# Ten fillers in one piece ahead of the bias products, the spectral weights in two packs, and the transform's matrix on ScalarE's queue

## Chip, cores and metric

One Trainium2 chip, eight NeuronCores. Every core runs the same program on one sequence of 512 tokens of 128 numbers; the cores don't talk to each other. The metric is the device time of one execution in microseconds (us), that of the slowest core.

## What is computed

Four layers, each `x = x + layernorm(layer(layernorm(x)))`: a frequency-domain attention, a mixture of experts, a causal attention, and a feed-forward block whose weights are mixed from a router's output. The change touches only the first:

```python
qkv = query @ w_qkv.T + b_qkv                     # 128 features, 16 heads of 8
q_fft, k_fft, v_fft = DFT over tokens, first 64 frequencies, times freq_q, freq_k, freq_v
scores = sum over a head's features of real(q_fft * conj(k_fft))
attn = softmax(scores over the frequencies, the others being zero)
out = real(inverse-like transform of attn * v_fft)
out @ w_out.T + b_out
```

The transform is applied first and the projection after it, as both are linear, so a bias reaches only frequency zero.

## The kernel before

All weights of a core are packed into wide tensors and loaded once. `PACKS` names them: p0 is the transform's matrix `fwd` (512 columns of 4 bytes in each of 128 partitions, 256 KB), p1 the projection `wqkvT`, the filters `fq`, `fk`, `fv`, the block matrix `head_ones` that sums a head's features, and `woutT` (416 KB), p2 the way back. The queue of SyncE (SP) issues x, p0, p1, p2 and so on in this order, without waits, each with a semaphore of its own; ScalarE's queue issues only `bqkv`, the row of biases, and then loads its table of functions.

What runs on each engine is written out by hand, and so is its order. In the first layer:

- VectorE (DVE) waits for x, makes the statistics `st` and `mv` of four tiles (lines 851, 857); GpSimd (POOL) makes the reciprocal root `rstd` in two halves (line 303, semaphore `n_rstd`); DVE makes `xn` in two halves (line 866, `z_xn`).
- TensorE (PE) adds four products with `fwd` in bank 0 (`z_dft`). ScalarE (ACT) copies them out as `xf` (line 393, `z_xf`). TensorE makes the spectra of k, q and v with `wqkvT` in three banks, on top of the bias products.
- The bias products: three products of a bias row with one number, `dc`, so that each writes one column. They need `bqkv` and run ahead of everything else. In the trace a product of 32-bit numbers is shown as two.
- DVE makes `fqk` from fq and fk (line 976), `kw` (979), `qk` (982) and `vw` (984, with fv). TensorE makes the scores with `head_ones`. Then come the softmax, `of`, the product with `woutT`, DVE's copy `pb` (line 995), and the way back with p2.

Everything up to the end of the first layer is one chain from engine to engine, so TensorE has little to do. It is given fillers, called `keep_warm(n, bank)`: n products of a tile `idle` of zeros with itself, 512 columns each, written to a bank that nobody reads. `WARM_SPECTRUM` holds their numbers in this layer, in order: 8 at the start, 4 behind the bias products, 1 behind the wait for the first half of `rstd`, 1 behind the transform, 4 behind the scores, 3 behind the exponentials. TensorE takes its instructions in order, so work that is ready stands behind the fillers ahead of it. All matmuls are recorded on line 501.

The later layers have fillers too. In the third, q and k in 16-bit parts go out to DRAM and come back spread over partitions as Q and K (queue of SP). In the last, `mixer` and `TW1T` make the mixed weights.

Of the kernel before, what the change touches and what calls it, by code (L numbers as in the profile page):

```python
# [19 lines left out]
P = 128  # L20
CORES, S, D = 8, 512, 128
# [3 lines left out]
M = 64  # L25
# [25 lines left out]
OUTPUTS_AFTER = 18  # L51


WARM_SPECTRUM = (8, 4, 1, 1, 4, 3)
WARM_NORMS = ((6, 3, 3, 3, 4), (4,), (6, 3, 3, 3, 4))
WARM_TURN = ((1, 2), (1, 2), (1, 0))
WARM_STACKS = 4
# [7 lines left out]

PACKS = {
    "p0": dict(fwd=T * P),
    "p1": dict(wqkvT=3 * D, fq=M, fk=M, fv=M, head_ones=P, woutT=D),
    "p2": dict(inv=S),
    "p3": dict(gateT=E, ebias=E, needed=E * E, swuT=HID),  # L70
    "p4": dict(wupT=E * HID),
# [39 lines left out]
def build(nc, a, out):  # L111

    with ExitStack() as ctx:
# [3 lines left out]
        def sem(name):  # L117
            return ctx.enter_context(nc.semaphore(name))

        def sems(names):  # L120
            return [sem(n) for n in names.split()]
# [4 lines left out]
        packs, w = {}, {}  # L126
        for pack, parts in PACKS.items():
# [70 lines left out]
        loaded = {p: sem(p + "_loaded") for p in PACKS}  # L198
# [5 lines left out]
        n_var, n_rstd, n_sum, n_settled, n_spread = sems("n_var n_rstd n_sum n_settled n_spread")  # L204
        z_xn, z_dft, z_xf, z_qkv, z_qk, z_score, z_max, z_exp = sems(
            "z_xn z_dft z_xf z_qkv z_qk z_score z_max z_exp")
# [18 lines left out]
        @block.sync  # L225
        def _(sp):
            def load(pack):
                sp.dma_start(packs[pack][:], a[pack]).then_inc(loaded[pack], 16)

            sp.dma_start(x[:], x_dram).then_inc(x_loaded, 16)  # L230
            load("p0")
            load("p1")
            load("p2")
            load("p3")
            load("p4")
            load("p5")
            sp.dma_start(swdT[:], a["swdT"]).then_inc(swdT_loaded, 16)
            load("p6")
            load("p7")
            sp.dma_start(Tb[:], a["Tb"]).then_inc(late_loaded, 16)  # L240
            sp.dma_start(TW1T[:], a["TW1T"]).then_inc(tw_loaded, 16)
            sp.dma_start(TW2T[:], a["TW2T"]).then_inc(tw_loaded, 16)


            sp.wait_ge(ones16_made, 1)
            sp.dma_start(K[KQ:KS].rearrange("o h s -> o (h s)"), ones16[:]).then_inc(a_ones, 16)


            def keep(which, i):
                place = q_dram[i] if which == 0 else k_dram[:, i]  # L250
                sp.dma_start(place.rearrange("d h s -> h d s"), qkp[:, i, which, :]).then_inc(a_kept[which][i], 16)

            def spread_q(g):
                if g == 0:
                    for i in range(PARTS):
                        sp.wait_ge(a_kept[0][i], 16)
                heads = slice(g * HG, (g + 1) * HG)
                sp.dma_start(Q[0:KQ, heads],
                             q_dram[:, :, heads].rearrange("i d h s -> (i d) (h s)").unsqueeze(1)
                             .broadcast_to([PARTS * HD, PARTS, HG * S])).then_inc(a_spread[g], 16)  # L260

            def spread_k(g):
                if g == 0:
                    for j in range(PARTS):
                        sp.wait_ge(a_kept[1][j], 16)
                heads = slice(g * HG, (g + 1) * HG)
                for i in range(PARTS):
                    sp.dma_start(K[i * PARTS * HD:(i + 1) * PARTS * HD, heads],
                                 k_dram[:, :, heads].rearrange("d j h s -> (d j) (h s)")).then_inc(a_spread[g], 16)

            def spread(g):
                spread_q(g)
                spread_k(g)

            for i in range(PARTS):
                for which in range(2):
                    sp.wait_ge(a_part[which], i + 1)
                    keep(which, i)
            spread(0)

            def shift(g):

                sp.wait_ge(a_sh, g + 1)
                sp.dma_start(Q[KQ:KS, g * HG:(g + 1) * HG].rearrange("o h (t s) -> o (h t) s", t=T), shp[:, g, :])\
                    .then_inc(a_shifted[g], 16)

            shift(0)
            for g in range(1, G):
                spread(g)
                shift(g)  # L290

            for n, tiles in enumerate(LAST_PARTS):
                sp.wait_ge(f_x, n + 1)
                sp.dma_start(out_dram[:, tiles], x[:, tiles]).then_inc(x_stored, 16)
            sp.wait_ge(x_stored, 16 * len(LAST_PARTS))
# [92 lines left out]
        @block.scalar  # L388
        def _(act):

            act.dma_start(bqkv[:], a["bqkv"]).then_inc(bqkv_loaded, 16)
            act.wait_ge(z_dft, 1)
            nc.scalar.activation(xf[:], ps[:, 0, 0:P], ACT.Copy).then_inc(z_xf, 1)
# [105 lines left out]
        def _(pe):  # L499
            def mm(o, lhsT, rhs, start=True, stop=True, **kw):  # L500
                return nc.tensor.matmul(o, lhsT, rhs, start=start, stop=stop, **kw)  # L501

            def keep_warm(n, bank=3):

                for _ in range(n):
                    mm(ps[:, bank, :], idle[:, 0:P], idle[:])
# [23 lines left out]
            pe.wait_ge(idle_made, 1)  # L530
            keep_warm(WARM_SPECTRUM[0], 7)
            pe.wait_ge(bqkv_loaded, 16)
            pe.wait_ge(dc_made, 1)
            for i in range(3):
                mm(ps[:, SPECTRA_IN[i], 0:1], bqkv[0:1, i * D:(i + 1) * D], dc[0:1, 0:1], stop=False, skip_group_check=True)
            keep_warm(WARM_SPECTRUM[1], 7)
            pe.wait_ge(n_rstd, 1)
            keep_warm(WARM_SPECTRUM[2], 7)
            pe.wait_ge(loaded["p0"], 16)
            for t in range(T):  # L540
                if t % 2 == 0:
                    pe.wait_ge(z_xn, t // 2 + 1)
                last = mm(ps[:, 0, 0:P], xn[:, t, :], w["fwd"][:, t * P:(t + 1) * P], start=t == 0, stop=t == T - 1)
            last.then_inc(z_dft, 1)
            keep_warm(WARM_SPECTRUM[3], 7)
            pe.wait_ge(loaded["p1"], 16)
            pe.wait_ge(z_xf, 1)
            for i in (1, 0, 2):
# [1 line left out]
                    .then_inc(z_qkv, 1)  # L550
            pe.wait_ge(ident_made, 1)
            mm(ps[:, 3, 0:D], ident[0:1, :], bqkv[0:1, 3 * D:4 * D], stop=False, skip_group_check=True)
            pe.wait_ge(z_qk, 1)
            for i in range(2):
                last = mm(ps[:, 2, 0:M + 1], w["head_ones"], qk[:, i, :], start=i == 0, stop=i == 1)
            last.then_inc(z_score, 1)
            keep_warm(WARM_SPECTRUM[4], 7)
            pe.wait_ge(z_exp, 1)
            keep_warm(WARM_SPECTRUM[5], 7)
            pe.wait_ge(z_of, 1)  # L560
            mm(ps[:, 3, 0:D], of[:].rearrange("p r f -> p (r f)"), w["woutT"], start=False, skip_group_check=True)\
                .then_inc(z_proj, 1)
# [207 lines left out]
            def next_maxima(n):  # L770
                for g, k in [b for _, b in zip(range(n), banks)]:
                    if g and k == SHIFT_TURN:
                        shift_turn(g - 1)
                    max_scores(g, k)
# [71 lines left out]
        def _(dve):  # L846
# [133 lines left out]
            dve.wait_ge(z_qkv, 2)  # L980
            dve.wait_ge(d_step, zeroed)
            nc.vector.tensor_tensor(qk[:, :, 0:M], spectra[0], kw[:], ALU.mult).then_inc(z_qk, 1)
            dve.wait_ge(z_qkv, 3)
            weighed = step.mark(nc.vector.tensor_tensor(vw[:], spectra[2], w["fv"].unsqueeze(1).to_broadcast([P, 2, M]), ALU.mult))
            dve.wait_ge(z_score, 1)
# [246 lines left out]
```

## Time and profile before

| | us |
|---|---|
| runs of the kernel before, lowest and highest | 116.67, 120.54 |
| median of the two | 118.61 |
| the profiled execution's own time | 117.52 |
| its span on the slowest core, core 0 | 115.8 |
| spans of the eight cores | 111.6 to 115.8 |
| TensorE busy on core 0 | 99.0 (86%) |
| DVE, ScalarE, GpSimd busy on core 0 | 73.0, 48.8, 39.1 |

The span goes from the first to the last instruction of a core; the execution's time is 1.7 us longer than the longest span. Busy time of TensorE contains the fillers, so its share says little about work.

### The profile page before, as it was taken

What the parts mean: (1) busy time and instruction counts of PE and PEld (TensorE: products, weight loads), DVE (VectorE), ACT (ScalarE), POOL (GpSimd) and SP (SyncE); (2) the same over time, 40 slices, a digit from 0 to 9 for tenths busy, and PEclk for the clock granted to TensorE, in tenths of its full rate; (3) what the DMA queues carried; (4) which work ended last, traced back from release to release, by engine and by line L of the source; (5) the groups of instructions that cost most, each with busy time, mean ns of one, the idle gap of its engine ahead of it and who ended that gap; (6) DMA issues with size and microseconds to landing.
All of it is one profiled execution on the core that took longest, in us unless ns stands there. A gap on an engine that the chain in (4) does not pass through costs nothing.

```text
span 115.8 us, 1961 instructions; the slowest of 8 cores (111.6 to 115.8 us)
## 1 busy us (share of the span) xinstructions
PE 99.0 (86%) x688; PEld 52.1 (45%) x688; DVE 73.0 (63%) x244; ACT 48.8 (42%) x72; POOL 39.1 (34%) x93
## 2 busy tenths in 40 slices
PE   5959989899998798887499999989997987899930
PEld 2527553548884464242263355334343334553920
DVE  0162469579898729998298677573032892499382
ACT  4000540255790168800197377459696004126200
POOL 2079518740015504300026125225263386100080
PEclk9976999999999999999999999999999999999995
DMA  1999999997000006347711501600000000000003
GB/s 34 221 297 309 311 338 340 345 342 270 2 0 6 0 3 169 103 96 149 143 27 57 149 0 28 185 0 4 0 0 6 0 0 0 0 0 0 0 0 91
DMA packets 4448, 11.65 MB, mean 101 GB/s; under 512 B 677, under 2 KB 2710, under 8 KB 4183
## 3 DMA queue, kind: packets, MB, share of 16 engines
q1 hardware_dynamic: 4437, 11.53, 34.2%
q8 instruction: 5, 0.08, 0.3%
q14 instruction: 4, 0.03, 0.1%
q10 hardware_dynamic: 2, 0.00, 0.0%
HBM read 10.45 MB, written 1.05 MB: 99 GB/s over the span
## 4 chain that ended last, share of the span: by engine, by line
PE 54%; DVE 18%; DMA 11%; POOL 5%; ACT 4%; issue 4%; SPq 2%; DVEq 0%; ACTq 0%; POOLq 0%
PE banks L501 50%; DMA K<-k_parts 5%; DMA x<-in_x 4%; POOL rstd L303 3%; DVE st L851 3%; DVE mx L1086 2%; DMA q_parts<-qkp 2%; ACT probs L462 2%; PE banks L604 2%; PE banks L764 1%; DVE u L1024 1%; PE banks L523 1%; DVE mv L857 1%; DVE xn L866 1%; DVE prod L903 1%
## 5 line engine op out<-in xcount | busy, mean ns | idle before, releaser
L1086 DVE TENSOR_REDUCE mx<-banks 128x1 f32<-128x384 f32 (+3 forms) x44 | 25.8, 636 | 7.9 <-PE banks L501 7.6
L462 ACT ACTIVATE probs<-banks 128x1024 f32<-128x1024 f32 x20 | 20.1, 1024 | 14.9 <-PE banks L501 14.7
L501 PE MATMUL banks<-idle 128*128 128x512 bf16 x76 | 21.5, 407 | 3.0 <-POOL rstd L303 1.3
L373 POOL TENSOR_SCALAR_AFFINE_SELECT probs<-probs 128x256 f32<-128x256 f32 (+1 forms) x28 | 11.8, 441 | 28.9 <-ACT probs L462 28.7
L501 PE MATMUL banks<-k_in_group,q_in_place 128*128 128x256 bf16 (+3 forms) x64 | 16.2, 301 | 1.8 <-DVE mx L1086 1.1
L501 PE MATMUL banks<-Q,K 73*128 73x384 bf16 (+2 forms) x64 | 14.2, 301 | 2.1 <-DMA K<-k_parts 2.1
L501 PEld LDWEIGHTS banks<-idle 128*128 128x128 bf16 x76 | 7.1, 104 | 13.4 <-POOL rstd L303 3.4
L501 PE MATMUL banks<-probs,V 128*32 128x512 f32 (+3 forms) x128 | 11.6, 444 | 0.6 <-POOL probs L373 0.6
L501 PE MATMUL banks<-causal,ident 128*128 128x128 bf16 (+1 forms) x52 | 11.5, 230 | 0.0
L310 POOL TENSOR_TENSOR ve<-mv,eps 128x2 f32<-128x2 f32 (+1 forms) x9 | 1.8, 195 | 28.6 <-DVE mv L857 28.6
L501 PE MATMUL banks<-xT,p 128*128 128x256 f32 (+2 forms) x24 | 9.5, 512 | 1.2 <-ACT xT L482 0.8
L501 PEld LDWEIGHTS banks<-Q,K 73*128 73x128 bf16 x64 | 5.2, 97 | 10.7 <-issue 6.4
L330 POOL TENSOR_SCALAR x<-x,shift_of 128x128 f32<-128x128 f32 x12 | 7.3, 629 | 7.0 <-DVE mx L1086 5.1
L501 PEld LDWEIGHTS banks<-k_in_group,q_in_place 128*128 128x128 bf16 x64 | 5.6, 97 | 7.7 <-issue 3.2
L1024 DVE SCALAR_TENSOR_TENSOR u<-banks,gate 128x704 bf16<-128x704 f32 x8 | 6.8, 885 | 0.5 <-PE banks L501 0.3
L422 ACT ACTIVATE hid<-banks 128x640 bf16<-128x640 bf16 (+1 forms) x8 | 5.8, 757 | 2.2 <-PE banks L604 2.1
L303 POOL TENSOR_TENSOR rstd<-vx,minus_half 128x2 f32<-128x2 f32 x8 | 5.7, 715 | 2.2 <-DVE vx L922 2.1
L303 POOL TENSOR_TENSOR rstd<-ve,minus_half 128x2 f32<-128x2 f32 (+1 forms) x9 | 6.2, 691 | 0.7
L1125 DVE SCALAR_TENSOR_TENSOR p<-TW2T,gates,p 128x256 f32<-128x256 f32 x16 | 6.4, 475 | 0.0
L501 PEld LDWEIGHTS banks<-xT,p 128*128 128x128 f32 (+1 forms) x24 | 3.8, 183 | 5.2 <-issue 2.4
L1096 DVE COPY p<-banks 128x512 f32<-128x512 f32 (+1 forms) x4 | 2.1, 553 | 6.3 <-PE banks L501 6.3
L501 PEld LDWEIGHTS banks<-causal,ident 128*128 128x128 bf16 x52 | 5.1, 98 | 1.6
(135 smaller groups left out, 139.0 us busy)
## 6 DMA issues: line engine op xcount, KB each, us to landing
TW1T<-in_TW1T SPq DMA_DIRECT2D x1, 2048.0 KB, 16.8
TW2T<-in_TW2T SPq DMA_DIRECT2D x1, 2048.0 KB, 22.7
p<-in_p SPq DMA_DIRECT2D x2, 704.0 KB, 9.7
Q<-q_parts SPq DMA_DIRECT2D x4, 288.0 KB
K<-k_parts SPq DMA_DIRECT2D x12, 96.0 KB
p<-in_p SPq DMA_DIRECT2D x1, 731.5 KB, 12.1
p<-in_p SPq DMA_DIRECT2D x2, 256.0 KB, 5.8
p<-in_p SPq DMA_DIRECT2D x1, 416.0 KB, 5.7
```

The lines of the kernel that those rows point to most:

```text
L303: nc.gpsimd.tensor_tensor(o[:, tiles], source[:, tiles], minus_half[:, tiles], ALU.pow).then_inc(n_rstd, 1)
L330: last = nc.gpsimd.tensor_scalar(x[:, t, :], x[:, t, :], shift_of[:, t:t + 1], None, ALU.subtract)
L373: last = nc.gpsimd.affine_select(out=diagonals, in_=diagonals, pattern=[[0, diagonals.shape[1]], [1, P]], base=0, channel_multiplier=-1, c ...
L422: nc.scalar.activation(hid[:, t % 2, first:end, :], ps[:, 4 + half, :].bitcast(BF16)[:, 0:(end - first) * P].rearrange("p (c s) -> p c s", ...
L462: nc.scalar.activation(probs[:, g % 2, 2 * j:2 * j + 2, :], ps[:, bank:bank + 2, :], ACT.Exp, scale=SCALE)\
L501: return nc.tensor.matmul(o, lhsT, rhs, start=start, stop=stop, **kw)
L604: last = nc.tensor.transpose(ps[:, 4 + half, :].bitcast(BF16)[:, (c - first) * P:(c - first + 1) * P], u[:, t % 2, c * P:(c + 1) * P], ide ...
L851: return step.mark(nc.vector.bn_stats(out=st[:, t, :], in_=rows(t)))
L1024: nc.vector.scalar_tensor_tensor(out=o, in0=ps[:, 2 * half:2 * half + 2, 0:PAIR].rearrange("p k (e n) -> p k e n", e=2), scalar=0.0, in1=g ...
L1086: nc.vector.tensor_reduce(out=mx[:, first:first + heads, t], in_=scores, op=ALU.max, axis=AX_X)\
L1096: nc.vector.tensor_copy(oT[:, g % 2, queries], ps[:, 6, queries]).then_inc(a_ot, 1)
L1125: added = nc.vector.scalar_tensor_tensor(out=mW2[:, cols], in0=TW2T[:, expert, cols], scalar=gates[:, expert:expert + 1], in1=before[:, cols],
```

## The change

Four edits. The fillers and bias products: `WARM_SPECTRUM` loses its second number, and there are 10 fillers, the bias products, the wait for `rstd`, and 1 filler, where there were 8, the bias products, 4, the wait, and 1. p1 is cut in two packs, p1 with `wqkvT`, fq and fk (256 KB) and p1b with fv, `head_ones` and `woutT` (160 KB), with a wait of its own on TensorE ahead of the scores and on DVE ahead of `vw`. ScalarE's queue issues p0 ahead of `bqkv`, and SP no longer does. The numbers of the later fillers of this layer (1, 4, 3) stay and only move up one index.

```diff
-WARM_SPECTRUM = (8, 4, 1, 1, 4, 3)
+WARM_SPECTRUM = (10, 1, 1, 4, 3)
 ...
-    "p1": dict(wqkvT=3 * D, fq=M, fk=M, fv=M, head_ones=P, woutT=D),
+    "p1": dict(wqkvT=3 * D, fq=M, fk=M),
+    "p1b": dict(fv=M, head_ones=P, woutT=D),
 ...
             sp.dma_start(x[:], x_dram).then_inc(x_loaded, 16)
-            load("p0")
             load("p1")
+            load("p1b")
             load("p2")
 ...
         def _(act):
 
+            act.dma_start(packs["p0"][:], a["p0"]).then_inc(loaded["p0"], 16)
             act.dma_start(bqkv[:], a["bqkv"]).then_inc(bqkv_loaded, 16)
 ...
+            pe.wait_ge(n_rstd, 1)
             keep_warm(WARM_SPECTRUM[1], 7)
-            pe.wait_ge(n_rstd, 1)
-            keep_warm(WARM_SPECTRUM[2], 7)
             pe.wait_ge(loaded["p0"], 16)
 ...
             mm(ps[:, 3, 0:D], ident[0:1, :], bqkv[0:1, 3 * D:4 * D], stop=False, skip_group_check=True)
+            pe.wait_ge(loaded["p1b"], 16)
             pe.wait_ge(z_qk, 1)
 ...
             nc.vector.tensor_tensor(qk[:, :, 0:M], spectra[0], kw[:], ALU.mult).then_inc(z_qk, 1)
+            dve.wait_ge(loaded["p1b"], 16)
             dve.wait_ge(z_qkv, 3)
```

On TensorE, at the start of the program, the kernel before has:

```order
L498 UNCONDITIONAL_BRANCH [waits barrier_Pool_Activation_PE_DVE_SP_release]
L501 MATMUL banks<-idle 128x512 [waits idle_made]
L501 MATMUL banks<-idle 128x512 x7
L501 MATMUL banks<-dc,bqkv 128x1 [waits dc_made,bqkv_loaded]
L501 MATMUL banks<-dc,bqkv 128x1 x2
L501 MATMUL banks<-idle 128x512 x4
L501 MATMUL banks<-idle 128x512 [waits n_rstd]
L501 MATMUL banks<-p0,xn 128x128 [waits z_xn,p0_loaded]
```

and the changed kernel, whose matmuls are recorded on line 503:

```order
L500 UNCONDITIONAL_BRANCH [waits barrier_Pool_Activation_PE_DVE_SP_release]
L503 MATMUL banks<-idle 128x512 [waits idle_made]
L503 MATMUL banks<-idle 128x512 x9
L503 MATMUL banks<-dc,bqkv 128x1 [waits dc_made,bqkv_loaded]
L503 MATMUL banks<-dc,bqkv 128x1 x2
L503 MATMUL banks<-idle 128x512 [waits n_rstd]
L503 MATMUL banks<-p0,xn 128x128 [waits z_xn,p0_loaded]
```

Two of the four fillers between the bias products and the wait for `n_rstd` are now ahead of the bias products, and two are gone. On SP's queue the loads stand in this order before:

```order
L230 DMA x<-in_x 128x4x128
L228 DMA p0<-in_p0 128x512
L228 DMA p1<-in_p1 128x832
L228 DMA p2<-in_p2 128x512
L228 DMA p3<-in_p3 128x256
```

and now:

```order
L231 DMA x<-in_x 128x4x128
L229 DMA p1<-in_p1 128x512
L229 DMA p1b<-in_p1b 128x320
L229 DMA p2<-in_p2 128x512
L229 DMA p3<-in_p3 128x256
```

p0 has gone from SP's queue, p1 stands right behind x, and p2 has as many loads ahead of it as before. ScalarE's queue begins with two loads now:

```order
L392 DMA p0<-in_p0 128x512
L393 DMA bqkv<-in_bqkv 1x512
L395 ACT_TABLE_LOAD
L395 ACTIVATE xf<-banks 128x128
L397 ACTIVATE fexp,fsum<-banks,fmax 128x65
```

The load of p0 is ahead of bqkv and of the table load; the rest of ScalarE's order is as it was.

## Rows read from the trace of the kernel before

**Rows 1.** Spans and mean granted TensorE clock of the cores.

```profile
core 0: 115.8 us, clock 0.974
core 1: 115.5 us, clock 0.985
```

**Rows 2.** Timeline, core 6: start us, us, engine line, out<-in xcount [idle <-releaser].

```profile
3.80 0.68 DVE L851 BATCH_NORM_STATS2 st<-x 128x6 f32<-128x128 f32 x3 [2.60 <-DMA x<-in_x]
12.62 0.29 DVE L995 COPY pb<-banks 128x128 f32<-128x128 f32 x1 [0.58 <-PE banks L501]
...
1.24 3.56 PE L501 MATMUL banks<-idle 128*128 128x512 bf16 x8 [1.24 <-DVE idle L971]
4.73 0.82 PE L501 MATMUL banks<-dc,bqkv 1*128 1x1 f32 x6
5.49 1.25 PE L501 MATMUL banks<-idle 128*128 128x512 bf16 x5
7.38 0.71 PE L501 MATMUL banks<-p,xn 128*128 128x128 f32 x4 [0.17 <-DVE xn L866]
8.62 0.94 PE L501 MATMUL banks<-xf,p 128*128 128x128 f32 x6 [0.31 <-DMA p<-in_p]
9.89 0.66 PE L501 MATMUL banks<-qk,p 128*128 128x65 f32 x4
...
8.13 0.28 ACT L393 ACTIVATE xf<-banks 128x128 f32<-128x128 f32 x1 [5.51 <-PE banks L501]
```

**Rows 3.** Timeline, core 1, same stretch.

```profile
3.75 0.68 DVE L851 BATCH_NORM_STATS2 st<-x 128x6 f32<-128x128 f32 x3 [2.55 <-DMA x<-in_x]
5.74 0.60 DVE L866 TENSOR_SCALAR xn<-x,mv,rstd 128x128 f32<-128x128 f32 x2 [0.70 <-POOL rstd L303]
9.24 0.23 DVE L976 TENSOR_TENSOR fqk<-p 128x64 f32<-128x64 f32 x1 [1.96 <-DMA p<-in_p]
14.59 0.29 DVE L995 COPY pb<-banks 128x128 f32<-128x128 f32 x1 [0.58 <-PE banks L501]
...
4.76 1.44 PE L501 MATMUL banks<-dc,bqkv 1*128 1x1 f32 x6
6.13 2.31 PE L501 MATMUL banks<-idle 128*128 128x512 bf16 x5
8.24 1.91 PE L501 MATMUL banks<-p,xn 128*128 128x128 f32 x8
```

**Rows 4.** Timeline, core 4: DVE's copy pb.

```profile
13.15 0.29 DVE L995 COPY pb<-banks 128x128 f32<-128x128 f32 x1 [0.58 <-PE banks L501]
```

**Rows 5.** Timeline, core 0, same stretch.

```profile
5.42 0.68 DVE L851 BATCH_NORM_STATS2 st<-x 128x6 f32<-128x128 f32 x3 [4.23 <-DMA x<-in_x]
7.43 0.61 PE L501 MATMUL banks<-idle 128*128 128x512 bf16 x1 [1.27 <-POOL rstd L303]
10.27 0.28 ACT L393 ACTIVATE xf<-banks 128x128 f32<-128x128 f32 x1 [7.65 <-PE banks L501]
```

**Rows 6.** Timelines: first Q,K product of core 0; TW1T products of cores 1 and 6.

```profile
56.63 0.38 PE L501 MATMUL banks<-Q,K 73*128 73x512 bf16 x1 [2.10 <-DMA K<-k_parts]
98.41 3.31 PE L501 MATMUL banks<-TW1T,mixer 128*32 128x512 f32 x16
96.19 1.93 PE L501 MATMUL banks<-TW1T,mixer 128*32 128x512 f32 x16
```

**Rows 7.** Timeline, core 0: the first issues of SP's queue.

```profile
0.79 0.44 SPq L230 DMA_DIRECT2D x<-in_x  x1
1.29 2.88 SPq L228 DMA_DIRECT2D p<-in_p  x6
```

**Rows 8.** Page, part 2: GB/s of core 0 in 40 slices of 2.9 us.

```profile
GB/s 34 221 297 309 311 338 340 345 342 270 2 0 6 0 3 169 103 96 149 143 27 57 149 0 28 185 0 4 0 0 6 0 0 0 0 0 0 0 0 91
```

**Rows 9.** Windows, core 1 then core 0: busy time by engine, PEclk, DMA share, GB/s.

```profile
0.00:3.70 3.70, 2.46 (x6) 0.88 (x7) 0.28 (x2) 1.28 (x1) 0.71 (x9) 1.00 0.47 125
2.00:3.00 1.00, 1.00 (x4) 0.37 (x3) 0.00 (x0) 0.62 (x1) 0.00 (x0) 1.00 0.55 116
```

More of the change, by code:

```diff
@@ L544, in _ @@
             last.then_inc(z_dft, 1)
-            keep_warm(WARM_SPECTRUM[3], 7)
+            keep_warm(WARM_SPECTRUM[2], 7)
             pe.wait_ge(loaded["p1"], 16)
@@ L556, in _ @@
             last.then_inc(z_score, 1)
+            keep_warm(WARM_SPECTRUM[3], 7)
+            pe.wait_ge(z_exp, 1)
             keep_warm(WARM_SPECTRUM[4], 7)
-            pe.wait_ge(z_exp, 1)
-            keep_warm(WARM_SPECTRUM[5], 7)
             pe.wait_ge(z_of, 1)
```

## Prediction

> **What bounds the kernel now.** I read the cores' spans first: 111.6 to 115.8 us, core 0 and core 1 the slowest and only 0.3 us apart [rows 1]. All cores run the same program, so what sets the time is what the slowest has lost against the fastest, core 6. Then I read the start of cores 0, 1 and 6 in the timelines, because the change touches only the first 15 us.
>
> On core 6, x lands at 3.80 (DVE's first statistics), TensorE makes the last products with xn at 7.38, after a wait for DVE's second half, and ends the transform in time for ScalarE's copy xf at 8.13, the products of the spectra start at 8.62 after a wait of 0.31 us for a pack, and DVE's copy pb is at 12.62 [rows 2]. The reader is to see that TensorE is never late there: the five fillers before xn take 1.25 us, and xn is waited for behind them. The path is x landing, then 4.33 us to xf, then 0.49 to the products, then 4.00 to pb.
>
> On core 1, x lands at 3.75, as early, and xn's first half is ready at the same time (DVE starts it at 5.74), but pb is at 14.59 [rows 3]. TensorE never left the lower of its two levels (1.2 GHz): its five fillers take 2.31 us where core 6 needs 1.25, the bias products 1.44 against 0.82, xn's products 1.91 in one piece. (The granted clock column reads 1.00 in this stretch on both cores, so the durations are the evidence here.) The fillers stand in front of work that is ready from 6.3 on and hold it until 8.24. Cores 2 and 7 show the same two numbers (8.24 and 14.59), while cores 3, 4 and 5 are like core 6, with pb at 13.15 on core 4 and earlier on the others [rows 4]: three cores of eight lose 2 us here.
>
> On core 0, x lands only at 5.42. TensorE did reach 2.4 GHz (bias products 0.82 us), idled 1.27 us and fell back to half; but its filler at 7.43 ends before xn's first half is there at about 8.0, so TensorE is not in the way. Core 0 is late by its x, and by some 0.54 us of half clock in the transform (xf 4.85 us after x, not 4.33) [rows 5].
>
> Two later draws make up the rest: the wait for K through DRAM (core 0 idles 2.10 us, cores 1 and 6 show no such wait) and the clock in the last stage (3.31 us on core 1 for the TW1T products that take 1.93 on core 6) [rows 6]. The change touches neither.
>
> **Removed and moved: fillers and bias products.** Before, 8 fillers, bias products, 4, then 1 behind the reciprocal root, then xn. Now 10, bias products, 1 behind the root, xn. Two fillers go and two move ahead. On a core like core 1, with nothing else changed, ten fillers at 0.42 each (five from 6.13 to 8.24 [rows 3]) end at 5.6, the bias products at about 7.05, one filler at 7.5, and xn starts there instead of 8.24: at least 2 x 0.42 = 0.85 us less even if the clock never rises. But the clock should rise: core 6 was at the upper level by its bias products at 4.73, at the end of 3.5 us of fillers in one piece [rows 2]; core 1 was not yet there at 4.76, and did not get there in the 5.5 us after it, 1.44 of them products of one column. Ten in a piece give a core that is not yet there 0.85 us more before these come. Then xn goes when it is ready, and core 1 follows core 6's path: 3.75 + 4.33 + 0.49 + 4.00 = 12.57 against 14.59, a gain of 2.0 us, which I take for these three cores, with 0.85 as the lower bound. For cores like 6 it is zero: the filler they lose was in front of nothing. For core 0 it is zero too, or a loss: TensorE is empty earlier before the same late x and falls to half clock as it does now.
>
> What is the gain worth in the kernel's time? Core 1 ends 0.3 us before core 0. If the draws fell again just like this, the slowest core would still be core 0, gain 0. If the slowest is a core of core 1's kind (three of eight, and such a core ends last whenever it also draws the wait for K or the last clock drop), it is 2.0. Drawing start, K wait and last stage for eight cores at random from the eight cores' rows, a median of the slowest comes out 0.7 us lower. I take **-1.0**, the middle of 0 and 2.0 and near that draw.
>
> **Moved: p0 to ScalarE's queue.** Before, SP issues x at 0.79 and p0 at 1.29, about 0.5 us an issue [rows 7]. Now p0 (256 KB) is issued on the other queue as early as x (256 KB), and bqkv and the table load behind it come 0.5 us later. The table is needed at 8.13, bqkv now behind ten fillers at 5.1 or later instead of 4.7; both are covered. p1 moves up one place on SP. The cost is x: it sets the path on every core once TensorE doesn't. Loads run at 297 to 345 GB/s once they run [rows 8], so 256 KB is 0.76 to 0.88 us. If p0 shares from the first packet, x lands up to 0.9 later; but already now core 1 has moved 125 x 3.7 = 460 KB when x lands at 3.7 [rows 9], so p0 already competes for a part. Bounds: 0 and +0.9. I take **+0.4**, the middle.
>
> The rule that speaks against the edit is in the Trainium skill, "DMA: Bandwidth & Descriptors", on queues and arbitration: each DMA engine takes turns between the queues that have work, packet by packet; and its main page, "Trainium Kernel Development and Optimization", Key Constraints, says that issuing from several engines only saves the sequencer's issue time. By that, x would pay the whole 0.9; by my reading of the rows it pays half. The trace of before has no two big loads on different queues at once, so it can't decide.
>
> **Two packs.** p1 shrinks from 416 to 256 KB, so what the products of the spectra wait for has 160 KB less in front of it, about 0.5 us at 311 GB/s [rows 8]. On core 6 the wait for p1 was 0.31, so it is 0 now, gain up to 0.3 on on-time cores; on core 1 p1 landed only at 9.24 (DVE's fqk waited 1.96) [rows 3] and would hold the faster TensorE at 9.2, so without this split its gain would be 1.4, not 2.0. p1b has as many bytes ahead of it as p1 had and lands at about 8.6 to 9.2 (the waits for p1 on cores 6 and 1 [rows 2, 3]); head_ones is needed 1.27 us after the products start (8.62 to 9.89 on core 6) so at 9.6 to 9.9, and fv on DVE no earlier than kw, 0.6 after their start. Two waits are added; behind DVE's wait stands only vw, behind TensorE's the scores. Cover 0.4 us or more on TensorE; if it is gone the price is what p1b is late, under 0.5. Cost 0. SP issues as many loads before p2 as before, so nothing behind is later.
>
> **Sum.** The profiled execution took 117.52 us (span 115.8 and 1.7 around it); -1.0 + 0.4 + 0 = -0.6, that is **116.9 us**. It lies between the two runs shown (116.67 and 120.54, median 118.61); the profiled one is nearer to the lower, and I go by it.
>
> **Rivals.**
> 1. x pays in full. p0 beside x costs 0.9 us on all cores, and the slowest is again a core whose x is late, as core 0: nothing gained, 117.5 + 0.9 = 118.4 us, slower. It decides from the point at which x's delay is larger than what TensorE gives back. For it: core 0's x was already 1.6 us later than the others', while its core moved only 116 GB/s from 2 to 3 us [rows 9]. Against it: part of the competition is there already.
> 2. Full gain: a core of core 1's kind was the one that mattered, and x pays nothing: 117.5 - 2.0 = 115.5 us. For it: three of eight cores lose these 2 us.
> 3. The clock falls instead. With four fillers fewer between the bias products and xn, TensorE does less from 5.5 to 8 us on the cores that are fast now, and falls to half as core 0 did after its 1.27 us of idle: 0.54 us on xf, and up to 0.5 more if the products of the spectra run at half too, on top of the 0.4 for x: 117.5 - 1.0 + 0.4 + 1.0 = 117.9 us. Against it: core 6 has a gap of this kind before xn's second half and kept its clock.
> 4. It does nothing: the slowest core is made by K's wait and the last stage, which stand as they are, and x's delay is 0 to 0.2: 117.5 us.
>
> **How the numbers follow.** Forecast (-0.6, own range 116.3 to 117.4): 0.42. Rival 1: 0.20; rival 2: 0.15; rival 3: 0.11; rival 4: 0.12. A difference of 2% is 2.35 us, about what a measurement of this kernel can tell from no change. Only the full gain with a luckier draw of the later parts passes it downward: 0.12. Upward, rival 1 or 3 with an unlucky draw: 0.07. Within: 0.81. The range runs from 115.2 (rival 2 and a little) to 118.6 (rival 1 and a little).
>
> **What would show it.** In the changed profile: on every core TensorE's xn products should start within 0.2 us of DVE's first half, and pb within 8.9 us of x's landing; no core with xn's products of 1.9 us and an on-time x. x's first statistics at 4.1 to 4.4 in the middle of the cores (before 3.9); at 4.8 rival 1 is right, at 3.9 no cost. The products of the spectra should not wait for p1, nor the scores for p1b. If pb's spread over the cores stays 2 us, or fillers before xn are still at half clock with xn waiting, the step on the unbroken piece is wrong. The prediction fails as a whole if the slowest core loses its time at another place than before.

## Result and profile after

The changed kernel takes 120.57 us (median of 11 runs, 119.31 to 122.14), the kernel before beside it 117.42 (median of 10): a ratio of 1.025, 95% interval 1.0195 to 1.0305. It is slower by 3 us, where the forecast was 116.9 and the range ended at 118.6. The interval's lower end lies just under 2%, so the direction is sure and a full 2% is not quite. The profiled execution took 120.54. The ratios in this document leave out executions more than 1.5% above the fastest of their kernel, which for a kernel whose x is late on cores drawn anew each time takes out ordinary ones too (four of the six of `e2_p0_act`), so for such kernels the medians are compared as well.

The spans of its cores, where before core 0 with 115.8 and core 1 with 115.5 were the slowest [rows 1]:

```profile
core 0: 118.1 us, clock 0.954
core 1: 112.2 us, clock 0.999
core 2: 115.8 us, clock 1.000
core 3: 115.4 us, clock 0.985
core 4: 113.2 us, clock 0.998
core 5: 118.6 us, clock 0.955
core 6: 118.8 us, clock 0.988
core 7: 114.9 us, clock 0.981
```

Three cores, 0, 5 and 6, are at 118 or more, and core 1 is at 112.2: the loss isn't on every core. Timeline of core 5, whose rows answer to [rows 2, 3 and 5]; first DVE, then TensorE, ScalarE's queue (ACTq) and SP's queue:

```profile
7.92 0.68 DVE L853 BATCH_NORM_STATS2 st<-x 128x6 f32<-128x128 f32 x3 [6.72 <-DMA x<-in_x]
19.73 0.29 DVE L998 COPY pb<-banks 128x128 f32<-128x128 f32 x1 [1.68 <-PE banks L503]
...
1.24 4.45 PE L503 MATMUL banks<-idle 128*128 128x512 bf16 x10 [1.24 <-DVE idle L973]
5.77 0.82 PE L503 MATMUL banks<-dc,bqkv 1*128 1x1 f32 x6
9.92 0.61 PE L503 MATMUL banks<-idle 128*128 128x512 bf16 x1 [3.32 <-POOL rstd L304]
10.65 2.07 PE L503 MATMUL banks<-p,xn 128*128 128x128 f32 x8
13.18 1.62 PE L503 MATMUL banks<-xf,p 128*128 128x128 f32 x6
15.45 1.12 PE L503 MATMUL banks<-qk,p1b 128*128 128x65 f32 x4
...
0.79 0.43 ACTq L392 DMA_DIRECT2D p<-in_p  x1
...
0.79 0.44 SPq L231 DMA_DIRECT2D x<-in_x  x1
```

x is used first at 7.92, where core 5 had it at 3.98 before. TensorE was warm (its bias products take 0.82), then it waits 3.32 us for `rstd`, which waits for x. Behind that wait its single filler takes 0.61, the products of the spectra 1.62 and the scores 1.12, where core 6 needed 0.94 and 0.66 [rows 2]. pb comes at 19.73. Core 1, which got x at 4.51:

```profile
4.51 0.68 DVE L853 BATCH_NORM_STATS2 st<-x 128x6 f32<-128x128 f32 x3 [3.31 <-DMA x<-in_x]
13.28 0.29 DVE L998 COPY pb<-banks 128x128 f32<-128x128 f32 x1 [0.58 <-PE banks L503]
...
5.62 1.10 PE L503 MATMUL banks<-dc,bqkv 1*128 1x1 f32 x6
7.24 0.68 PE L503 MATMUL banks<-p,xn 128*128 128x128 f32 x4 [0.20 <-DVE xn L868]
9.25 0.91 PE L503 MATMUL banks<-xf,p 128*128 128x128 f32 x6 [0.24 <-ACT xf L395]
```

That is the path that I forecast: xn's products wait 0.20 for DVE, the spectra wait for xf and no longer for p1 [rows 2], and pb is 8.77 behind x. The windows of core 5 (start:end, us, then busy time of PE, PEld, DVE, ACT and POOL, PEclk, DMA share, GB/s) show the granted clock:

```profile
6.00:9.00 3.00, 0.60 (x6) 0.51 (x5) 1.05 (x7) 0.00 (x0) 0.11 (x1) 1.00 0.92 274
9.00:12.00 3.00, 1.96 (x7) 1.49 (x8) 1.63 (x7) 0.00 (x0) 2.76 (x9) 0.50 0.99 319
18.00:21.00 3.00, 2.52 (x13) 1.68 (x12) 0.46 (x3) 1.80 (x2) 0.00 (x0) 0.79 1.00 346
```

TensorE is busy 0.60 of 3 us from 6 to 9, has 0.50 (the level of 1.2 GHz) from 9 on, and comes back to 2.4 GHz only between 18 and 21. The column doesn't show this on every core: on core 6 it reads 1.00 all along, while the products of the spectra and the scores take 1.62 and 1.11 us as on core 5. So here too the durations are the evidence.

All cores, start of the first statistics (x has landed) and of the copy pb, in us:

| core | 0 | 1 | 2 | 3 | 4 | 5 | 6 | 7 |
|---|---|---|---|---|---|---|---|---|
| x, before | 5.42 | 3.75 | 3.97 | 3.89 | 4.44 | 3.98 | 3.80 | 3.74 |
| x, after | 7.52 | 4.51 | 7.18 | 4.88 | 4.99 | 7.92 | 7.78 | 5.18 |
| pb, before | 14.67 | 14.59 | 14.59 | 12.61 | 13.15 | 12.84 | 12.62 | 14.59 |
| pb, after | 19.18 | 13.28 | 16.93 | 13.66 | 14.37 | 19.73 | 19.89 | 14.97 |

Where the 3.0 us are: on the slowest core of each, pb moved from 14.67 to 19.89, 5.2 later. From pb to the end the slowest core took 101.1 before (115.8 - 14.67) and 98.9 now (118.8 - 19.89). The 2.2 between them is the stretch from pb to the first Q,K product: 41.96 before on core 0, 2.10 of it the wait for K [rows 6], and 39.76 now on core 6, which doesn't wait for K:

```profile
19.89 0.29 DVE L998 COPY pb<-banks 128x128 f32<-128x128 f32 x1 [1.97 <-PE banks L503]
59.65 0.38 PE L503 MATMUL banks<-Q,K 73*128 73x512 bf16 x1
```

5.2 - 2.2 = 3.0, the difference of the spans. Core 6's own 7.3 us of late pb (12.62 to 19.89) are 4.0 of late x and 3.3 more behind it (pb 12.11 behind x, 8.82 before).

### The profile page after: what moved, and what is told of

Read it like the earlier page. It is cut to its first block, busy times and chain, and to the rows that moved or that the text cites. A ratio compares the mean times of both kernels' runs of the same rounds, so it can differ in the third digit from the quotient of the medians.

```text
span 118.8 us, 1960 instructions; the slowest of 8 cores (112.2 to 118.8 us)
## 1 busy us (share of the span) xinstructions
PE 102.7 (86%) x686; PEld 54.8 (46%) x686; DVE 73.2 (62%) x244; ACT 48.8 (41%) x72; POOL 38.9 (33%) x93
## 4 chain that ended last, share of the span: by engine, by line
PE 57%; DVE 24%; DMA 6%; POOL 4%; ACT 3%; issue 3%; DVEq 0%; ACTq 0%; POOLq 0%
PE banks L503 53%; DVE mx L1089 9%; DMA x<-in_x 6%; POOL rstd L304 3%; DVE st L853 3%; ACT probs L464 2%; PE banks L606 2%; PE banks L766 1%; DVE u L1027 1%; PE banks L525 1%; DVE mv L859 1%; DVE xn L868 1%; DVE prod L905 1%; DVE x L896 1%; ACT xT L484 1%
## 5 line engine op out<-in xcount | busy, mean ns | idle before, releaser
L503 PE MATMUL banks<-idle 128*128 128x512 bf16 x74 | 23.1, 444 | 4.5 <-POOL rstd L304 2.7
```

## Experiments

Ratios are to the kernel before on the same chip, with the 95% interval. "x at" is the start of the first statistics. The kernel before had medians of 116.8 to 117.1 on these chips. A trace is one execution, so its eight cores are eight draws, and its own time is named where it is far from the median.

**The parts one by one.** First the fillers alone, then p0's move alone, the packs alone, and the change without p0's move.

`e1_fillers`, the kernel before with

```diff
-WARM_SPECTRUM = (8, 4, 1, 1, 4, 3)
+WARM_SPECTRUM = (10, 0, 1, 1, 4, 3)
```

> Only the fillers change: ten in one piece, bias products, one. Theory Q (the queue: p0 on ScalarE's queue makes x land late, and the fallen clock follows from that): this alone is not slower, 116 to 117.5 us, x's first statistics between 3.7 and 4.5 us on most cores as before, xn products start within 0.2 us of xn. Theory F (the missing fillers between bias products and xn let TensorE's clock fall): this alone is slower, 119 to 121 us, with x on time and the transform's products at 2.07 us on several cores.

116.63 us, ratio 0.9918 [0.9873, 0.9962]. x at 3.73 to 4.30, as before. Core 0:

```profile
3.73 0.68 DVE L851 BATCH_NORM_STATS2 st<-x 128x6 f32<-128x128 f32 x3 [2.54 <-DMA x<-in_x]
5.62 1.44 PE L501 MATMUL banks<-dc,bqkv 1*128 1x1 f32 x6
7.39 1.92 PE L501 MATMUL banks<-p,xn 128*128 128x128 f32 x8
```

TensorE is at the lower level after ten fillers too, on cores 0, 2 and 4, and xn's products start at 7.39, where they started at 8.24 [rows 3]: 0.85 us, and no warmer. Of this 0.4 to 0.6 reaches pb, which is at 14.00, 14.03 and 14.17 on these cores (14.59 on core 1 before), because the products of the spectra now take 1.18 to 1.35 instead of 0.91. The other five have pb at 12.57 to 12.88, save core 7 at 14.08, where the products of xn and of the spectra took 2.07 and 1.46. By the ratio the edit alone makes the kernel faster by 0.8%; the medians, 116.63 beside 116.81, differ by 0.2 us.

`e2_p0_act`, the kernel before with

```diff
             sp.dma_start(x[:], x_dram).then_inc(x_loaded, 16)
-            load("p0")
...
         def _(act):
+            act.dma_start(packs["p0"][:], a["p0"]).then_inc(loaded["p0"], 16)
             act.dma_start(bqkv[:], a["bqkv"]).then_inc(bqkv_loaded, 16)
```

> Only p0 moves to ScalarE's queue ahead of bqkv. Theory Q: slower by 2 to 3 us, 119.5 to 120.5 us, x's first statistics at 4.5 to 8 us. Theory F: about the time of before, 117 to 118 us, with x late by under 1 us.

Median 119.62 us beside 116.81, which is 1.024; the ratio is 1.0129 [1.0045, 1.0213]. x at 4.60 to 4.88 on four cores and at 6.47, 7.35, 8.35 and 7.35 on cores 1, 2, 5 and 7. Core 2:

```profile
7.35 0.68 DVE L851 BATCH_NORM_STATS2 st<-x 128x6 f32<-128x128 f32 x3 [6.16 <-DMA x<-in_x]
19.21 0.29 DVE L995 COPY pb<-banks 128x128 f32<-128x128 f32 x1 [1.73 <-PE banks L501]
```

The whole picture of the changed kernel is there, late x and 11.86 us from x to pb, by this edit alone. (One thing is added: bqkv, behind p0, lands after the eight fillers have ended, and the bias products wait 1.1 to 1.6 us for it on cores 1, 5 and 7. xn isn't ready by then either.)

`e3_packs`, the kernel before with p1 in two packs and the two waits; `e4_p0_back`, the changed kernel with p0 back on SP's queue behind x:

```diff
             sp.dma_start(x[:], x_dram).then_inc(x_loaded, 16)
+            load("p0")
             load("p1")
...
-            act.dma_start(packs["p0"][:], a["p0"]).then_inc(loaded["p0"], 16)
```

> Only p1 is cut in two. Both theories: no difference that can be measured, 116.8 to 117.8 us. A third one (the extra load or wait costs): 118 us or more, with head_ones' products or vw behind a wait for p1b.

> The changed kernel with p0 back on SP's queue behind x. Theory Q: all of the loss goes and the gain of the fillers stays, 116 to 117 us. Theory F: 119 to 121 us, as the changed kernel.

The packs: 116.97 us, 0.9975 [0.9922, 1.0029], nothing that can be told from no change. The change without p0's move: 116.49 us, 0.9951 [0.9912, 0.9989], x at 3.57 to 4.23, and 3% under the changed kernel. So the one edit of p0 carries the whole loss, with the fillers of before (`e2_p0_act`) as with the new ones.

**What about p0: the queue or the order?** ScalarE issues p0 at 0.79, in the same moment as SP issues x. `e5_bqkv_first` leaves p0 on ScalarE's queue and only swaps its two loads in the changed kernel:

```diff
-            act.dma_start(packs["p0"][:], a["p0"]).then_inc(loaded["p0"], 16)
             act.dma_start(bqkv[:], a["bqkv"]).then_inc(bqkv_loaded, 16)
+            act.dma_start(packs["p0"][:], a["p0"]).then_inc(loaded["p0"], 16)
```

`e6_p0_ahead_on_sp` puts p0 on SP's queue, ahead of x:

```diff
+            load("p0")
             sp.dma_start(x[:], x_dram).then_inc(x_loaded, 16)
...
-            act.dma_start(packs["p0"][:], a["p0"]).then_inc(loaded["p0"], 16)
```

> The changed kernel with ScalarE's two loads swapped: bqkv first, so p0 is issued at about 1.3 us, 0.5 us behind x. Theory O (order: what is issued first gets the DMA engines first, x starts 0.7 us late and runs into the slow stretch from 4 to 6 us): x's first statistics at 3.7 to 4.5 us, 116.3 to 117.5 us. Theory T (two queues share by turns, whichever came first): x at 4.5 us or more on most cores, 118.5 to 120.5 us.

> Fillers and packs as changed, both loads on SP's queue, but p0 ahead of x. Theory O: x is as late as in the changed kernel, 4.5 to 8 us, and the time 119.5 to 121 us. Theory T: no second queue, so x is later only by p0's bytes, 4.5 to 5.5 us, and the time 117 to 118.5 us.

The swap: 116.40 us, 0.9916 [0.9877, 0.9955], x at 3.54 to 4.25 on all eight cores. Core 0, ScalarE's queue and DVE:

```profile
0.79 0.52 ACTq L392 DMA_DIRECT2D bqkv<-in_bqkv  x1
1.34 0.37 ACTq L393 DMA_DIRECT2D p<-in_p  x1
...
3.91 0.68 DVE L853 BATCH_NORM_STATS2 st<-x 128x6 f32<-128x128 f32 x3 [2.71 <-DMA x<-in_x]
12.69 0.29 DVE L998 COPY pb<-banks 128x128 f32<-128x128 f32 x1 [0.58 <-PE banks L503]
```

p0 is issued 0.55 us later, and x loses nothing. By the records of single packets, x's first packet starts at 1.9 to 2.2 here and at 1.9 to 2.0 before, but at 2.4 to 3.0 in the changed kernel, where p0's start at 1.8 to 2.4. A second queue by itself does no harm.

p0 ahead of x on one queue: 118.42 us, 1.0127 [1.0088, 1.0165], x at 4.44 to 5.64, about 1 us late, 1.9 at most, although the first packet of x starts as late as in the changed kernel (2.6 to 3.0) and SP issues p1 as closely behind x (0.46 us, there 0.50). These are the numbers of theory T, not of O, while the swap came out as O said. So neither theory holds alone: p0 ahead of x on the same queue costs about 1 us, and it costs 2 to 4 us on half of the cores only when it is issued on another queue in the same moment. The clock falls on four cores, as on core 0; the trace is of an execution of 121.82 us, where the six others took 118.2 to 119.0, so how many cores it falls on in those isn't shown:

```profile
4.95 0.68 DVE L853 BATCH_NORM_STATS2 st<-x 128x6 f32<-128x128 f32 x3 [3.75 <-DMA x<-in_x]
17.05 0.29 DVE L998 COPY pb<-banks 128x128 f32<-128x128 f32 x1 [1.97 <-PE banks L503]
...
10.21 1.62 PE L503 MATMUL banks<-xf,p 128*128 128x128 f32 x6
```

The Trainium skill, "DMA: Bandwidth & Descriptors", Queues, rings and completion order, says that a DMA engine takes turns packet by packet between the queues that have work. By this x would pay p0's share, up to 0.9 us: cores 1, 3 and 4 of the changed kernel agree (0.55 to 0.99 late), cores 7 (1.4) and 0, 2, 5 and 6 (2.1 to 4.0) don't. Its main page, "Trainium Kernel Development and Optimization", Key Constraints, says that several issuing engines save only issue time; the swap (0.9916) beside `e4_p0_back` (0.9951) agrees, their intervals overlap.

**How much is the clock?** `e7_hold_clock` adds 14 fillers to the changed kernel, behind the bias products, so that TensorE doesn't idle until x is there:

```diff
             for i in range(3):
                 mm(ps[:, SPECTRA_IN[i], 0:1], bqkv[0:1, i * D:(i + 1) * D], dc[0:1, 0:1], stop=False, skip_group_check=True)
+            keep_warm(14, 7)
             pe.wait_ge(n_rstd, 1)
```

> The changed kernel with 14 more fillers between the bias products and the wait for the reciprocal root. They keep TensorE busy to about 9.5 us at 2.4 GHz. x stays late (4.5 to 8 us). If the fallen clock is worth what the trace shows (pb 11.7 to 12.1 us behind x instead of 8.8), the slowest cores gain 3 us: 117 to 118.5 us, with pb 8.8 to 9.3 behind x on the late cores. If the clock falls for another reason, it stays at 120 to 121 us.

118.58 us, 1.0163 [1.0086, 1.0241]. Core 0, whose x is as late as in the changed kernel:

```profile
7.52 0.68 DVE L854 BATCH_NORM_STATS2 st<-x 128x6 f32<-128x128 f32 x3 [6.32 <-DMA x<-in_x]
16.30 0.29 DVE L999 COPY pb<-banks 128x128 f32<-128x128 f32 x1 [0.58 <-PE banks L503]
...
12.26 0.91 PE L503 MATMUL banks<-xf,p 128*128 128x128 f32 x6 [0.24 <-ACT xf L395]
```

With x at 7.52 in both kernels, pb is at 16.30 here and 19.18 there: the fall of the clock costs a late core 2.9 us. (The trace is of the fastest execution, 117.02 us.) What it is worth in time is less than the 3 us expected, and less sure: by the ratios 1.0 us (1.0163 and 1.025, their intervals overlap), by the medians 1.6 (118.58 beside 117.0, 120.57 beside 117.42), and the fillers hold up the cores whose x is early (on core 5 x at 4.37, pb 10.75 behind it).

**Why is x late by up to 4 us?** In the records of single packets most take 0.03 to 0.2 us, but some take 1 to 2.3 us. Over all eight cores and the first 9 us these are 96 before and 49 in the changed kernel, and 73 and 43 of them begin between 3.8 and 6 us. Nearly all are packets of the weights. Windows of core 5, the kernel before and then the changed one:

```profile
4.00:5.00 1.00, 1.00 (x6) 0.39 (x4) 0.98 (x6) 0.00 (x0) 0.05 (x1) 1.00 0.98 61
5.00:6.00 1.00, 1.00 (x7) 0.66 (x8) 0.29 (x3) 0.00 (x0) 0.92 (x3) 1.00 0.57 100
```

```profile
4.00:5.00 1.00, 1.00 (x3) 0.30 (x2) 0.00 (x0) 0.00 (x0) 0.00 (x0) 1.00 1.06 210
5.00:6.00 1.00, 0.92 (x4) 0.23 (x3) 0.00 (x0) 0.00 (x0) 0.00 (x0) 1.00 0.76 111
```

Before, core 5's engines are held (share 0.98) and move 61 GB/s, but x has landed at 3.5 by then. In the changed kernel x's last packets, sent later, fall into this stretch: they end at 4.15 to 4.8 on four cores and at 6.9 to 7.6 on cores 0, 2, 5 and 6. On these four, 85 to 92 of x's 512 packets start only after 5.0 us, and nearly all of them take under 0.1 us once they start: they are held before they start, and aren't slow themselves. Is the stretch a fixed time after the start, or the load of the weights? Two single executions of the kernel before, with SP waiting for x ahead of the weights, and with x sent late besides:

```diff
+            sp.wait_ge(bqkv_loaded, 16)
             sp.dma_start(x[:], x_dram).then_inc(x_loaded, 16)
+            sp.wait_ge(x_loaded, 16)
             load("p0")
```

(`e9_x_alone` has the second wait only, `e10_x_alone_late` both.)

> The kernel before with SP waiting for x's landing before it issues p0 and the rest, so p0 lands late and the time is not the question. Theory L (the slow stretch comes from load: it begins some 2 us after the cores start to pull weights): x lands at 3.6 to 4.2 us on every core, also on one that would be late, and the packets of over 1 us move from 3.8 to 6 us to 5.5 us or later. Theory A (the slow stretch stands at a fixed time of the program, whatever runs): packets of over 1 us still begin at about 3.8 us.

> As the run before, but x itself is issued only when bqkv has landed, at about 3 us, and nothing else is loading. Theory L: x takes 2.9 to 3.3 us from issue to landing, as when it was first. Theory A: x runs into the stretch and takes 4 us or more on several cores.

`e9_x_alone`: 116.94 us, x at 3.48 to 3.83 on all eight cores (3.74 to 5.42 before). Its packets of over 1 us move back with the weights, though not as far as expected: 40 in the first 9 us, the first at 4.8, and 7 of them before 6 us. `e10_x_alone_late`: 118.4 us. Its cores 5 and 0, SP's queue and DVE:

```profile
2.15 0.44 SPq L231 DMA_DIRECT2D x<-in_x  x1
5.24 0.68 DVE L853 BATCH_NORM_STATS2 st<-x 128x6 f32<-128x128 f32 x3 [4.04 <-DMA x<-in_x]
...
2.09 0.44 SPq L231 DMA_DIRECT2D x<-in_x  x1
4.80 0.68 DVE L853 BATCH_NORM_STATS2 st<-x 128x6 f32<-128x128 f32 x3 [3.61 <-DMA x<-in_x]
```

x's packets travel from 3.2 to 4.9 there, well into the stretch, and take 0.56 us at most: x is in use 2.7 to 3.1 us after its issue, as when it is sent at 0.79. So the stretch isn't at a fixed time, it comes with the weights: no packet that starts before 6.9 us takes over 1 us in this execution.

`e13_hold_weights` takes the weights away from the changed kernel's x, `e14_small_packets` gives p0 packets as small as x's (p0 lies in DRAM in another order, in pieces of 512 bytes), and `e15_changed_again` is the changed kernel beside them:

```diff
             sp.dma_start(x[:], x_dram).then_inc(x_loaded, 16)
+            sp.wait_ge(x_loaded, 16)
             load("p1")
```

```diff
-            act.dma_start(packs["p0"][:], a["p0"]).then_inc(loaded["p0"], 16)
+            act.dma_start(packs["p0"][:].rearrange("p (t c) -> p t c", t=T), a["p0"].rearrange("t p c -> p t c")).then_inc(loaded["p0"], 16)
...
+    arrays["p0"] = arrays["p0"].reshape(P, T, P).transpose(1, 0, 2)
```

> The changed kernel, but SP issues p1 and the rest only when x has landed; p0 is still first, on ScalarE's queue. Theory L (x's last packets are held by the load of the weights behind it, which it meets because it starts 0.7 us late): x's first statistics at 4.3 to 5.2 us on every core, none at 6 us or later. Theory T (the other queue's packets alone hold it): x at 6 to 8 us on three or four cores as in the changed kernel. The time says less, since p1 comes late: 117.5 to 119.5 us.

> The changed kernel with p0 laid out in DRAM so that it loads in packets of 512 bytes, as x does, instead of 2048. If the engines take turns packet by packet, so that a 2048-byte packet of p0 passes for each 512 of x, equal packets give x more of the engines: half of its packets in by 3.3 us instead of 3.4 to 4.5, fewer cores with x at 6 us or later, 118 to 119.5 us. If it is the head start and not the turns, x is as in the changed kernel: 119.5 to 121 us.

> The changed kernel once more, beside the two others on the same chip: 119.5 to 121 us, x's first statistics at 6.5 to 8 us on three to five cores and at 4.5 to 5.2 on the others.

The changed kernel again: 119.91 us, 1.0225 [1.0134, 1.0316], with x late (6.89 to 7.68) on cores 1, 3, 4 and 6 this time: four of eight again, but others. Weights held back: 118.39 us, 1.0105 [1.0015, 1.0195]. The latest x of its eight cores, on core 1:

```profile
5.88 0.68 DVE L854 BATCH_NORM_STATS2 st<-x 128x6 f32<-128x128 f32 x3 [4.68 <-DMA x<-in_x]
```

x at 4.52 to 5.88, on three cores above the 5.2 expected but on none at 6 or later: p0 beside x costs about 1 us (up to 2), and the 2 to 3 more on some cores don't come without the weights behind. They don't come from the weights alone either: in `e6_p0_ahead_on_sp` these stand behind x as well, and x is at 5.64 at the latest. It takes both, a second queue with p0 in the same moment and the weights close behind x. The clock still falls on cores 2 and 4 (pb 12.0 and 12.1 behind x); with the 1 us of x this can be why the time doesn't go all the way back, but the two weren't separated.

Small packets: 120.09 us beside 117.09 (1.026 by the medians, 1.0156 [1.0004, 1.0308]). The trace is of its fastest execution, 118.36 us, and has x at 6.49 to 7.43 on cores 0, 3, 5 and 7, four of eight as before. (bqkv, behind p0, is late too: the bias products wait about 3 us for it on cores 3, 5 and 7.) Core 5:

```profile
7.43 0.68 DVE L853 BATCH_NORM_STATS2 st<-x 128x6 f32<-128x128 f32 x3 [6.23 <-DMA x<-in_x]
```

So the size of p0's packets isn't what makes x late. The packet records show more. x's first packets are ahead of p0's in this execution (1.9 to 2.1 us, p0's 2.4 to 3.3), and half of x is in at 2.7 to 3.5 us (3.4 to 4.5 in the changed kernel, 2.6 to 3.1 before), and yet its last packets end at 6.1 to 7.1 on the four late cores. So the head start that p0 has in the changed kernel isn't what makes x late by 2 us and more either; what is left is p0's packets in flight beside x's, with the weights behind.

**A version without the cold cores?** `e8_bias_behind` is `e4_p0_back` with 11 fillers, and with the bias products behind the transform, in place of its filler; `e11_bias_in_gap` has them between the wait for `rstd` and xn's products; `e12_bias_behind_fuller` is `e8_bias_behind` with a filler more ahead of xn and one between its halves. The edit of `e8_bias_behind`:

```diff
-WARM_SPECTRUM = (10, 1, 1, 4, 3)
+WARM_SPECTRUM = (11, 1, 0, 4, 3)
...
-            pe.wait_ge(bqkv_loaded, 16)
-            pe.wait_ge(dc_made, 1)
-            for i in range(3):
-                mm(ps[:, SPECTRA_IN[i], 0:1], bqkv[0:1, i * D:(i + 1) * D], dc[0:1, 0:1], stop=False, skip_group_check=True)
...
             last.then_inc(z_dft, 1)
-            keep_warm(WARM_SPECTRUM[2], 7)
+            pe.wait_ge(bqkv_loaded, 16)
+            pe.wait_ge(dc_made, 1)
+            for i in range(3):
+                mm(ps[:, SPECTRA_IN[i], 0:1], bqkv[0:1, i * D:(i + 1) * D], dc[0:1, 0:1], stop=False, skip_group_check=True)
```

> p0 back on SP, 11 fillers, and the bias products behind the transform in place of its one filler, so that nothing with one column stands between the fillers and xn. If it is the bias products that keep three cores of eight at half clock until 10 us, no core is: the transform's products take 0.7 to 1.5 us everywhere, pb is at 12.4 to 13.4 us on every core with x on time, and the time is 115 to 116.3 us. If the clock depends on something else, two or three cores still have products of 1.9 us and the time is that of before less 0.5: 116.3 to 117 us.

> p0 on SP, 11 fillers, bias products between the reciprocal root and xn, where TensorE waits 0.7 us anyway, one filler between xn's halves and two behind the transform. If the bias products cost nothing there, pb is 8.7 to 8.8 us behind x on most cores; the time is 115.3 to 116.3 us. If they come at half clock on some cores, xn starts at 7.3 us there and the time is 116.3 to 117 us.

> The run with the bias products behind the transform, plus a second filler ahead of xn and one between its halves. If one core of that run fell to half clock for lack of work between 6 and 9 us, none does here: the products of the spectra take 0.94 us everywhere, pb is 9.0 us behind x, and the time is 115.3 to 116.3 us. If the fillers are in the way, the products with xn start later than 0.8 us behind xn and the time is 116.5 us or more.

`e8_bias_behind`: 116.62 us, 0.9949 [0.9917, 0.9981], above the 115 to 116.3 expected. Cores 6 and 2:

```profile
6.53 0.68 PE L503 MATMUL banks<-p,xn 128*128 128x128 f32 x4 [0.34 <-DVE xn L867]
12.83 0.29 DVE L997 COPY pb<-banks 128x128 f32<-128x128 f32 x1 [0.58 <-PE banks L503]
...
9.35 1.65 PE L503 MATMUL banks<-xf,p 128*128 128x128 f32 x6
16.15 0.29 DVE L997 COPY pb<-banks 128x128 f32<-128x128 f32 x1 [1.91 <-PE banks L503]
```

No core is unwarmed any more, but core 2's clock falls at the products of the spectra. In the trace of `e12_bias_behind_fuller` that isn't seen: pb at 12.62 to 13.42 on all eight cores (12.61 to 14.67 before), and yet 116.44 us, 0.9941 [0.9896, 0.9987]. `e11_bias_in_gap`: 116.00 us, 0.9923 [0.9882, 0.9963], with pb at 14.4 to 14.5 on three cores. On two of these, 0 and 7, the bias products take 1.44 us behind eleven fillers and the first products with xn 1.23, where `e8_bias_behind`, with eleven fillers and one more, has them at 0.68 on seven cores of eight. None is better than the fillers alone (0.9918) or the swap (0.9916). Evening out the start over the cores gives 0.6%, not the 2 us that separate the cores: the spans of `e12_bias_behind_fuller` still go from 111.6 to 114.7 us, while its pb lies within 0.8 us, so most of that difference comes behind pb.

## Why the prediction was wrong

**What bounds the kernel: right in part.** Cores late by TensorE at half clock, and core 0 late by its x, are in the trace as described. But the start is worth less than the 2 us on three cores suggest: with pb even on all cores (`e12_bias_behind_fuller`) the time is 0.6% lower. Two readings are slightly off: xf on core 0 is 0.52 late, not 0.54 (4.85 - 4.33), and its filler at 7.43 ends at 8.04, with xn's first half at 8.01 and not ahead of it.

**The term for the fillers (-1.0): the size fits partly by luck, half its reason fell.** `e1_fillers` gives -0.8% by the ratio, 1.0 us, with an interval of 0.4 to 1.5, and 0.2 us by the medians. But "the clock should rise" did not hold: three cores of eight stayed at the lower level behind ten fillers. The 0.85 us of fillers come out of the way of xn, and 0.4 to 0.6 of it is left at pb, less than the lower bound. That -1.0 fits comes from halving a 2.0 that wasn't there. In the changed kernel the gain can't come in on the cores that matter, since x is late there.

**The term for p0 (+0.4, bounds 0 and +0.9): the step that failed.** x pays 0.55 to 1.0 us on cores 1, 3 and 4, 1.4 on core 7, and 2.1 to 4.0 on cores 0, 2, 5 and 6. Two things were wrong in the reasoning. The lower bound came from bytes: 460 KB moved when x lands [rows 9] was read as "p0 already competes", but on that core the packets of p0 began at 2.9, when most of x was in (90% by 3.0, the last at 3.4), and `e5_bqkv_first` shows that p0 this far behind costs nothing; p0 in the same moment is new competition. And the upper bound took the full rate, 297 to 345 GB/s [rows 8], while the first windows held 116 GB/s [rows 9] and 61 to 100 (core 5, above): the price isn't p0's bytes at full rate, it is that, with p0 in flight on the other queue, x's tail is still to come when the other weights do (`e13_hold_weights`: without them none at 6 or later). Core 0's x at 5.42 [rows 5] may have been this same thing in small: the last packets of x end at 5.06 there, among packets of the weights that take up to 1.6 us, and with the weights held back no core was above 3.83 (`e9_x_alone`). That is one core in one execution, so it isn't shown. I named it under rival 1 and then set it aside.

**Two packs (0): right.** `e3_packs` measures 0.9975 with 1 in its interval. The wait for p1 is gone; the gain of up to 0.3 that I allowed for didn't show in x to pb, 8.78 on its on-time cores and 8.82 on core 6 before. Cores 3 and 4, which didn't wait for p1 before, had 8.72 and 8.71: the scores start 1.33 us behind the products of the spectra with two packs and 1.25 with one, so the split costs 0.08 us there, whose cause I didn't look for.

**The rivals.** Rival 1 (x pays in full, 118.4) had the right part and the right sign, but its price of 0.9 is what the cores that come off best pay. Rival 3 (the clock falls, 117.9) happened too, not by the missing fillers in the first place but with x late, and at 2.9 us on a late core where I had 1.0. With the fillers missing and x on time (`e4_p0_back`) x to pb is 8.8 us on five cores and 10.0 to 10.3 on three, on none near 12. The two are one mechanism in a row, and I priced them apart: a late x empties TensorE for 2 to 3.4 us, and then the spectra and mostly the scores too run at half clock. Less can do it: on core 2 of `e15_changed_again` x is at 5.22, TensorE idles 0.99 us, and pb is 12.11 behind x. Having four fillers fewer between adds little that the time shows: `e2_p0_act`, with the old fillers, is at 1.024 by the medians, the changed kernel at 1.024 (`e15_changed_again`) and 1.027. Rivals 2 (full gain) and 4 (nothing) fell.

**The sum** by what was measured: +3.98 for x and +3.29 behind it on the slowest core, from 12.62 to 19.89, instead of +0.4; the slowest core before had its pb at 14.67 and 2.2 us of later waits that the late cores of this execution didn't draw; 5.2 - 2.2 = 3.0.

**What would show it.** "x at 4.1 to 4.4 in the middle" came out at 4.51 to 7.92, with the middle at 6.2. "pb within 8.9 of x" held on cores 1 and 3 only. Products with xn of 1.9 us and more stand on every core but these two, also on core 4, whose x is at 4.99, and the spread of pb over the cores is 6.6 us (13.28 to 19.89), not under 2. What held: TensorE takes xn within 0.2 us of its first half, and the spectra don't wait for p1.

Open: what makes packets take 1 to 2.3 us, mostly from about 3.8 to 6 us, and what x's last packets wait for up to 7.6 us while p0 is on a second queue, but not when it is ahead of x on the same one. The runs show that it comes with the weights and not at a fixed time, and that neither the size of p0's packets nor its head start makes it; why it hits some cores and not others, and others in the next run, they don't show.

## What to carry to other kernels

The load that heads the chain must be first to be issued over all queues, not only first on its own: a 256 KB load issued in the same moment on another queue cost 3 us here, also in the form in which x's packets went first (`e14_small_packets`), and one 0.55 us later cost nothing. Ahead on the same queue it cost 1.4 us (118.42 beside 117.0). Bound what a load costs another by what packets and windows show at that time, not by bytes at full rate. And where a core waits between products at the upper clock, price the wait with the clock behind it: 4.0 us of late data cost core 6 here 7.3.

## What was new about the hardware

- With both queues issuing at 0.79, p0 on ScalarE's queue (packets of 2048 bytes) got its first packets at 1.8 to 2.4 us and x on SP's (512 bytes) at 2.4 to 3.0. With p0 in packets of 512 bytes too, x's began at 1.9 to 2.1 and p0's at 2.4 to 3.3; with p0 issued at 1.34, x's began at 1.9 to 2.2. x was late by 2 us and more on four cores of eight in the first two cases and on none in the third.
- While the weights load, engines can be held for 98% of a microsecond and move 61 GB/s (core 5, kernel before, 4 to 5 us); with x alone in flight at the same time, no packet of x took over 0.56 us (`e10_x_alone_late`).
- Products of one column between fillers: three cores of eight stayed at 1.2 GHz behind ten fillers and 1.44 us of bias products (`e1_fillers`); the traces of other executions have from none (`e15_changed_again`) to four (`e5_bqkv_first`). With these products moved away (`e8_bias_behind`, `e12_bias_behind_fuller`, which have more fillers too) four products with xn ran in 0.61 to 0.72 us on 15 cores of 16.
